# Row maxima transposed into two partition groups, their products on alternating halves of the array

## The diff under test

The maxima of a unit are no longer kept in 32 neighbouring columns but in columns 0 to 15 and 64 to 79 of a tile of 128; transposed, they lie in two groups of partitions, the first for the pairs of bank 0 of the PSUM buffer and the second for those of bank 1. The selecting matrix is laid out to match. In `weights` the four large products now come first; the eight small ones follow, each over 64 rows of the array instead of 128, alternately on the lower and the upper half and so alternately into bank 0 and bank 1. The transpose and ScalarE's copy of it cover 128 partitions instead of 32.

```diff
-        pick = sb("pick", [128, 4 * PAIRS * TOK], bf16)
+        pick = sb("pick", [128, 2 * PAIRS * TOK], bf16)
...
-        mx = sb("mx", [128, 2, 4 * PAIRS])
+        mx = sb("mx", [128, 2, 128])
...
-                    nc.tensor.transpose(p[0:4 * PAIRS, 0:128], mx[:, u % 2, :], ident[:, :]).then_inc(pe_mt.sem, 1)
+                    nc.tensor.transpose(p[:, 0:128], mx[:, u % 2, :], ident[:, :]).then_inc(pe_mt.sem, 1)
...
                     for a in range(4):
-                        o = p[:, a * 256:(a + 1) * 256]
-                        nc.tensor.matmul(o, ks[:, u % 2, 4 * s + a, :], qm[:, u % 2, 4 * s + a, :],
-                                         start=True, stop=False)
+                        nc.tensor.matmul(p[:, a * 256:(a + 1) * 256], ks[:, u % 2, 4 * s + a, :],
+                                         qm[:, u % 2, 4 * s + a, :], start=a % 2 == 0, stop=False,
+                                         skip_group_check=True)
+                    for odd in range(2):
                         for hp in range(2):
-                            m = 2 * (2 * (4 * s + a) + hp)
-                            last = nc.tensor.matmul(o[:, hp * 128:(hp + 1) * 128], pick[:, m * TOK:(m + 2) * TOK],
-                                                    mt[:, u % 2, :], start=False, stop=hp == 1)
+                            m = 8 * s + 4 * odd + 2 * hp
+                            for bank in range(2):
+                                c = 512 * bank + 256 * odd + 128 * hp
+                                rows = slice(64 * bank, 64 * bank + 64)
+                                last = nc.tensor.matmul(p[:, c:c + 128], pick[rows, m * TOK:(m + 2) * TOK],
+                                                        mt[rows, u % 2, :], start=False, stop=(odd, hp) == (1, 1),
+                                                        skip_group_check=True)
                     last.then_inc(pe_st.sem, 1)
...
-                    act(mt[0:4 * PAIRS, u % 2, :], slots.get("mt", u, nxt)[0:4 * PAIRS, 0:128], ACT.Copy,
+                    act(mt[:, u % 2, :], slots.get("mt", u, nxt)[:, 0:128], ACT.Copy,
                         scale=-1.0).then_inc(act_mt.sem, 1)
...
-            v.tensor_copy(pick[:, :].rearrange("p (n t) -> p n t", t=TOK),
-                          ident[:, 0:4 * PAIRS].unsqueeze(2).broadcast_to((128, 4 * PAIRS, TOK))).then_inc(setup_dve, 1)
+            for b in range(2):
+                rows = slice(64 * b, 64 * b + 64)
+                last = v.tensor_copy(pick[rows, :].rearrange("p (n t) -> p n t", t=TOK),
+                                     ident[rows, 64 * b:64 * b + 16].unsqueeze(2).broadcast_to((64, 16, TOK)))
+            last.then_inc(setup_dve, 1)
...
-                        v.tensor_reduce(mx[:, u % 2, s * 16:(s + 1) * 16],
-                                        slots.get("sm", 2 * u + s, nxt)[:, :].rearrange("p (n j) -> p n j", j=TOK),
+                        v.tensor_reduce(mx[:, u % 2, :].rearrange("p (b n) -> p b n", b=2)[:, :, 8 * s:8 * s + 8],
+                                        slots.get("sm", 2 * u + s, nxt)[:, :]
+                                        .rearrange("p (b n j) -> p b n j", b=2, j=TOK),
                                         AX.X, ALU.max).then_inc(dve_mx.sem, 1)
...
-            for t in (conv_w, w_qk, w_v, w_p, ks, mt, vt):
+            for t in (conv_w, w_qk, w_v, w_p, ks, mx, vt):
```

## The program it belongs to

```python
sim = jnp.einsum('bhic,bhjc->bhij', q, k) + pos_emb    # 64 x 64 per window and head
attn = jax.nn.softmax(sim, axis=-1)                    # subtracts the maximum of each row
out = jnp.einsum('bhij,bhjc->bhic', attn, v)
```

## Baseline

| | before |
|---|---|
| median of the timed runs | 11695.56 us |
| profiled execution, its own time | 11682.45 us |
| its span in the trace | 11680.6 us |
| TensorE products, busy | 9996.6 us (86%) |
| TensorE weight loads, busy | 7930.8 us (68%) |
| VectorE, busy | 7814.1 us (67%) |
| ScalarE, busy | 6975.6 us (60%) |
| GpSimd, busy | 3158.1 us (27%) |
| granted TensorE clock, mean | 0.92 |
| large product of `weights` (L728), 8192 records | 2911.6 us busy, mean 457 ns |
| small product of `weights` (L732), 8192 records | 1215.4 us busy, mean 233 ns |

### One profiled run, no edit

The page is one execution under the profiler, slowest core; times in us unless marked ns, Lnnn a source line. Parts: engine busy times, 40 slices in busy tenths (PEclk is TensorE's granted clock), DMA queues, the critical chain, the costliest instruction groups (busy, mean ns, idle before and its releaser), DMA issues.

```text
span 11680.6 us, 233170 instructions
## 1 busy us (share of the span) xinstructions
PE 9996.6 (86%) x92418; PEld 7930.8 (68%) x92418; DVE 7814.1 (67%) x11209; ACT 6975.6 (60%) x9665; POOL 3158.1 (27%) x1551
## 2 busy tenths in 40 slices
PE   6888888888888888888888888888888888888887
PEld 4666666666666666666666766666666666666666
DVE  5677676676766766667667676676676766766665
ACT  4556665566655666556666556665566655666555
POOL 1223232232222322223223222232232222322222
PEclk8999999999999999999999999999999999999998
DMA  2101111011111111110111101111011110111101
GB/s 43 35 21 23 35 37 35 21 23 36 37 35 25 18 36 36 36 30 13 37 36 36 36 18 26 36 37 35 21 23 36 37 35 21 23 36 37 36 21 21
DMA packets 1695777, 354.70 MB, mean 30 GB/s; under 512 B 1626000, under 2 KB 1629072, under 8 KB 1694608
## 3 DMA queue, kind: packets, MB, share of 16 engines
q1 hardware_dynamic: 1620880, 204.15, 11.5%
q10 hardware_dynamic: 73728, 134.25, 3.0%
HBM read 136.87 MB, written 134.22 MB: 23 GB/s over the span
## 4 chain that ended last, share of the span: by engine, by line
issue 38%; PE 29%; POOL 13%; DVE 12%; ACT 7%; ACTq 1%; SPq 1%; DMA 0%; POOLq 0%; DVEq 0%
POOL pr L1440 8%; PE large L728 6%; PE large L802 4%; DVE qm L1284 2%; PE large L592 2%; PE large L655 2%; PE large L719 2%; PE large L675 2%; PE large L659 1%; DVE g L1327 1%; PE large L732 1%; PE large L582 1%; PE small L699 1%; PE large L558 1%; ACT pr L1009 1%
## 5 line engine op out<-in xcount | busy, mean ns | idle before, releaser
L1440 POOL TENSOR_TENSOR pr<-pr 128x1024 bf16<-128x1024 f32 x1024 | 2023.9, 1976 | 6345.2 <-ACT pr L1009 6325.0
L728 PE MATMUL large<-qm,ks 128*128 128x256 f32 x8192 | 2911.6, 457 | 116.9 <-issue 110.6
L1009 ACT ACTIVATE pr<-large 128x1024 f32<-128x1024 f32 x1024 | 1048.7, 1024 | 1239.8 <-PE large L732 1227.1
L675 PE MATMUL large<-ks,qm 128*128 128x128 bf16 x8192 | 741.5, 259 | 954.7 <-ACT qm L956 579.0
L728 PEld LDWEIGHTS large<-qm,ks 128*128 128x128 f32 x8192 | 1447.2, 221 | 134.1 <-issue 133.4
L1284 DVE TENSOR_SCALAR qm<-qs,head 64x512 f32<-64x512 f32 x1024 | 919.8, 936 | 905.4 <-PE large L732 521.6
L1267 DVE TENSOR_REDUCE mx<-large 128x16 f32<-128x1024 f32 x1024 | 1205.6, 1219 | 451.3 <-PE large L675 439.1
L732 PEld LDWEIGHTS large<-mt,pick 128*128 128x128 bf16 x8192 | 874.2, 107 | 744.3 <-issue 186.6
L675 PEld LDWEIGHTS large<-ks,qm 128*128 128x128 bf16 x8192 | 641.4, 116 | 987.8 <-issue 986.5
L732 PE MATMUL large<-mt,pick 128*128 128x128 bf16 x8192 | 1215.4, 233 | 0.0
L571 PE MATMUL large<-qp,conv_w 128*128 128x512 bf16 x4608 | 1043.4, 380 | 14.7 <-DVE qp L1188 14.7
(11 more groups left out here) (138 smaller groups left out, 19128.1 us busy)
## 6 DMA issues: line engine op xcount, KB each, us to landing
gfo<-x SPq DMA_DIRECT2D x512, 256.0 KB, 4.1
out<-planes ACTq DMA_DIRECT2D x512, 256.0 KB, 2.2
vt<-vs SPq DMA_DIRECT2D x2048, 32.0 KB, 2.9
qm<-pos_t SPq DMA_DIRECT2D x16, 64.0 KB
ks<-c_eye SPq DMA_DIRECT2D x16, 32.0 KB
xt<-L_conv_W SPq DMA_DIRECT2D x2, 144.0 KB
dft_h<-c_dft_h SPq DMA_DIRECT2D x1, 128.0 KB
inv_h<-c_inv_h SPq DMA_DIRECT2D x1, 128.0 KB
```

What stands on the lines that cost most here:

```text
L675: last = nc.tensor.matmul(p[:, (2 * a + hp) * 128:(2 * a + hp + 1) * 128], q_hi, k_hi, start=True, stop=True)
L728: nc.tensor.matmul(o, ks[:, u % 2, 4 * s + a, :], qm[:, u % 2, 4 * s + a, :], start=True, stop=False)
L1009: act(pr[:, s, :, :], slots.get("st", 2 * u + s)[:, :].rearrange("p (a n) -> p a n", a=4), ACT.Exp)\
L1440: eng.tensor_tensor(w.bitcast(bf16)[:, 0::2], w, w.bitcast(bf16)[:, 1::2], ALU.subtract)\
```

## Forecast, written ahead of the run

The prediction took TensorE's weights step as the bound: 0.33 us saved at full clock, 0.38 us in the mean, 390 us over 1,024 steps, six tenths (240 us) arriving, giving 11,450 us, range 11,310 to 11,630.

## Timing with the edit

The edit saved 1.5% of the run time.

| | before | after |
|---|---|---|
| median of the timed runs | 11692.55 us (4 runs) | 11510.31 us (4 runs, 11498.89 to 11528.39) |
| ratio, 95% interval | | 0.9847, [0.983, 0.9864] |
| span of the profiled execution | 11680.6 us | 11507.4 us |
| TensorE products, busy | 9996.6 us | 9742.0 us |
| VectorE / ScalarE / GpSimd, busy | 7814.1 / 6975.6 / 3158.1 us | 7780.2 / 6980.9 / 3148.1 us |

The kernel is 182 us (1.5%) faster. The timeline of TensorE after, with the same columns as the earlier trace rows: a step at the full clock, and one that starts after an idle gap.

A forecast was written before the change was run, and what follows sets the result against it.

The forecast's parts named there:

- What bounds the kernel there: Weights step: TensorE 86% busy, ScalarE waits 1227.1 us for the last small product; TensorE time removed mostly shortens the loop.
- Grouping: Weights step: putting large and small products together gives back about three alternation losses of about 0.04 us, 0.12 us.
- Overlap of the halves: Weights step: if both array halves work at once, the eight small streams shrink from 0.43 to about 0.22 us.
- The mean step: Weights step: 0.33 us saved at full clock, about twice that in some 15% at half clock; mean 0.38 us.
- Six tenths arrive: Whole kernel: of 390 us saved in the steps, 240 us reach the end, as VectorE is full in some stretches.
- The wider transpose and copy: Transpose to 128 instead of 32 partitions and its copy: column counts kept, so they should cost the same.
- The way to slower: Weights step: no overlap, eight drains of some 60 ns, 0.48 us against 0.12 saved; 11,915 us; chance of slower 0.11.

## Review

### Why the prediction was right, and where its terms were not

The measured 182 us has two parts. The first is TensorE's time in the weights steps, and there the cause is the order, not the halves. Before, each pair of small products was wedged between large ones. With the order changed and nothing else, every small product still over the whole array, the weights step fell from 2.35 to 2.18 us at the full clock and TensorE's time in all steps from 2876 to 2649 us; with the whole change it is 2.15 us and 2642 us. The loops over units got 229 us shorter with the order alone and 211 us with the whole change. The second part lies between the images. There the order alone gave back 136 us and the whole change only 37 us. So the order alone made the kernel just 68 us (0.6%) faster than the kernel before on the same chip, while the change, with the halves, made it 182 us (1.5%) faster. On one chip, the kernel with the order alone took 11607.32 us and the changed kernel, its small products sorted by half instead of alternating, 11503.56 us. The halves thus bring more than half of the gain, but not in the step, where the prediction put it.

- **What bounds the kernel there.** The prediction said that ScalarE waits for the last small product and the next scores wait for ScalarE, so TensorE time removed from the step shortens the loop. For the change it held: of 234 us taken out of the steps 211 us left the loops, and ScalarE's wait for the small products fell from 1227.1 to 1046.9 us.
- **Grouping, forecast 0.12 us a step.** Measured 0.17 us, with the order alone. Under-sized.
- **Overlap of the halves, forecast 0.21 us a step on top.** This is the term that was mis-sized. The overlap is real: with all eight products on one half the step took 2.37 us, with two halves 2.15, 0.22 us less. But going over to halves costs almost the same, and the forecast put that at nothing: one half instead of the whole array, same order and same eight streams, made the step 0.19 us longer (2.18 to 2.37), about 0.1 us on the way in and 0.09 us on the way out. Net 0.03 us. Its sign is in the loads: the first half-array load stands idle for 0.33 us or more in each of the 1,024 steps, until the last large product is nearly through. The Trainium skill, page "TensorEngine Tiling (Array Packing)", section "Tiling Modes", states that a change of tiling mode, not of tile alone, drains TensorE; by that rule one entry and one exit a step are paid and none between the halves, and the trace agrees.
- **The mean step, forecast 0.38 us less.** Measured 234/1024 = 0.23 us, mainly for the reason above. (Before, 710 of the 1,024 steps ran wholly at the full clock, 23 wholly at half of it and the rest in part; the forecast took 15% at half.)
- **Six tenths arrive.** Over the whole kernel 174 of 234 us arrived, about three quarters; within the loop nine tenths. The two errors, 390 us of saving instead of 234 and six tenths instead of three quarters, pull opposite ways, which is why 11,450 us and its range came out near the measured 11,510. That is luck. The share is no constant: with the order alone 227 us left the steps and 68 us arrived; with the small products left out altogether another 388 us went and about 100 us arrived, as TensorE's waits for VectorE grew; with all small products on one half nothing left the steps and the kernel was still 46 us faster than before; and where the steps were cut in two groups they took 90 us more, and the kernel only 0.1% more. Time that the loops lose or gain comes back in part between the images.
- **The wider transpose and copy, said to be free.** No cost shows: the whole-array products with the wide layout took 0.9932 of the time before, with the narrow one 0.9939, and the intervals of the two overlap.
- **The way to slower, draining at every change.** Part of it happened: entering and leaving the halves does cost about 0.2 us, but once a step. Where the step was cut in two groups, with two entries, it took 2.46 us and the kernel was back at 11685.91 us. Changing from half to half costs nothing that shows.
- **What was not forecast: the stretch between images.** The change gave back 37 us in 31 stretches (2586.3 to 2623.6 us): TensorE's idle time in one grew from 12.6 to 14.8 us, while its busy time at half the clock fell from 7.9 to 6.1 us. The growth comes with a wait of about 2 us for VectorE early in 23 of the 31 stretches, which no stretch before has. In the stretch that was read in pieces of 5 us, VectorE is full there (4.91 us busy of 5): a TensorE that is faster in the loop then waits for it at the loop's end. Without the halves, in the new order, all 31 stretches have this wait, the idle time is about the same, 14.5 us, but TensorE is busy at half the clock for 12.6 us instead of 6.1. Work at half the clock takes twice as long, so the 6.5 us more cost about 3.3 us a stretch, 100 us in all, and the stretches were 99 us longer (2722.4 us). That the halves bring this difference was shown twice, with the narrow and the wide layout; why the clock comes back sooner with them, and why the wait is missing in some stretches, stays open, and was not tried.

### What to carry to other kernels

Group products of one kind before asking the array to change its shape: here the order alone gave the step's saving, and a switch to half the rows was worth just its own price in the step, with eight products of 128 columns. Price a switch by a kernel that pays it and gains nothing from it, here all products on one half (0.19 us), and divide it by the products behind it. Do not take a step's saving for the kernel's: judge it stage by stage. The loop gave nine tenths of it, the stretch between images took a part back, through a wait for VectorE and, with the order alone, through the clock; a further cut was worth a quarter.

### What the runs showed of the hardware

- One entry into half-array products and one return cost 0.19 us a step in one comparison (2.18 to 2.37 us) and 0.31 us in another, where it also split the groups (2.15 to 2.46 us).
- A product over 64 rows takes its stream's full time: a start every 0.058 us in the mean on one half, against 0.056 us over the whole array. On two halves products start in pairs, 0.003 to 0.004 us apart.
- Alternation in the program was not needed: four products on the lower half followed by four on the upper took 0.33 us, as alternating ones did, and 0.54 us on one half alone (0.62 us with the last record's end). The Trainium skill, page "TensorE: Matmul & The Clock Gate", Part 3, has products start and end strictly in program order. Four in a row on one half at 0.056 us a start and then four on the other would need about 0.34 us from the first start to the last; measured is 0.19 us, in pairs 0.013 us apart. So the measurement speaks for an overlap across program order, though no run named the half of each record.
- The time at half clock after a gap depended on the kernel: with the same early wait of about 2 us and idle times of 14.8 and 14.5 us, TensorE was busy at half the clock for 6.1 us of a stretch between images after, and for 12.6 us with the order alone. The stretches had a median of 85.9 us and of 88.1 us.
